# A new order of the units of work on all five engines, with Tanh's table asked for ahead of its wait

### Which function is being tuned?

```python
x = x + _layernorm(L0_attn(_layernorm(x)))   # a scan over 16 states, then gated attention in chunks of 256
x = x + _layernorm(L0_ffn(_layernorm(x)))    # gated feed-forward, 384 hidden
x = x + _layernorm(L1_attn(_layernorm(x)))   # 16 heads of 8, causal over 256
x = x + _layernorm(L1_ffn(_layernorm(x)))    # 2 layers: window attention (8 heads of 64), then GELU feed-forward

# L0_attn
dt, Bm, Cm = split(xn @ xproj_w.T);  dt = softplus(dt @ dt_w.T + dt_b)
h = exp(dt * A) * h + dt * xn * B;  y = sum(h * C) + xn * D_p      # for each token
mx = silu(y);  v = silu(xn @ v_w.T + v_b)
u, z, r, hx = split(mx @ mx_w.T + mx_b)                             # sigmoid on u, silu on z and r
attn = softmax(q @ k.T + bias + mask)
h = silu(hx + (attn @ v) * r @ h_w.T + h_b);  out = residual + u * (h - residual)
# last part of each of the two layers of L1_ffn
a, g = split(layernorm(x) @ w1 + b1);  x = x + (a * gelu(g)) @ w2 + b2
```

### Which lines change?

ORDER is replaced as a whole: the same units stand in another sequence on every engine, and each product has the bank that goes with it. On ScalarE the gate's Tanh is now the first that needs Exp's table, and it stands before the first v and mx Tanh; at the end the three Gelus of half 0's second layer stand after half 1's variance, directly before half 1's. On VectorE both final statistics stand before half 0's last normalize. On GpSimd the zeroing of the query stack comes first, and the fill of the bias block, the values' ones and the rest (zeros) stands after eleven of the other units. On the queue two loads are exchanged. In the code of ScalarE, Tanh's helpers ask for the table before they wait for the product. The diff, cut to the lines around these places:

```diff
--- before.py
+++ after.py
@@ -176,100 +176,101 @@
     "PE": """
...
-        0.g_in.1.0@2 0.g_in.1.2@1 1.l_out.1.1@0 0.a_in.1.1@1 0.a_in.1.2@7 1.f_centre.1@0 0.a_in.1.0@6 1.f_var.1@7 0.f_out.1@1 1.g_in.1.2@0
-        1.g_in.1.1@2 1.g_in.1.0@3 1.a_in.1.2@0 1.a_in.1.1@2 1.a_in.1.0@7 1.f_out.1@0
...
+        1.a_in.1.0@4 1.a_in.1.2@7 1.a_in.1.1@5 0.f_out.1@6 1.f_out.1@7
     """,
     "DVE": """
...
-        1.scan.3 1.scan.2 0.scan.5 1.hc.1 0.scan.4 0.scan.6 0.scan.7 1.scan.1 0.hc.2 1.scan.0 0.scan.8 0.hc.3 0.scan.9 0.hc.4 0.scan.11 1.hc.0
-        0.scan.10 0.hc.5 1.scan.4 1.scan.5 0.scan.13 0.scan.12 0.scan.15 0.hc.6 0.scan.14 0.hc.7 1.scan.7 1.hc.2 1.scan.9 1.scan.6 0.mx 1.hc.3
-        1.scan.8 1.scan.11 1.hc.4 0.z 1.scan.10 1.scan.12 1.scan.13 1.hc.5 1.hc.6 1.scan.14 0.score_max 1.scan.15 1.hc.7 0.v_rows 0.probs 1.mx 1.z 0.r
...
-        0.lo.1.1 1.l_max.1.1.1 1.l_max.1.1.0 0.y1.1.1 1.lo.1.0 0.f_norm.1 1.lo.1.1 1.y1.1.0 1.y1.1.1 0.hh.1.2 0.hh.1.1 0.hh.1.0 1.f_norm.1
-        0.ln_stats.7 1.hh.1.2 1.hh.1.1 1.hh.1.0 0.normed.7 0.out 1.ln_stats.7 1.normed.7 1.out
...
+        0.hc.4 1.scan.4 1.scan.5 0.hc.5 0.scan.12 0.scan.13 0.scan.15 0.scan.14 0.hc.6 1.scan.7 1.scan.6 0.hc.7 1.hc.3 1.hc.2 1.scan.9 1.scan.8 0.mx
+        1.scan.10 1.scan.11 1.normed.0 1.v_rows 0.r 1.hc.4 0.z 1.hc.5 1.scan.12 1.scan.13 1.scan.15 1.hc.6 1.scan.14 0.score_max 1.hc.7 0.v_rows
+        0.probs 1.mx 1.z 0.hr 1.score_max 0.gated 0.ln_stats.1 1.probs 0.normed.1 1.r 1.hr 1.gated 0.fg.0 1.ln_stats.1 0.fg.2 0.fg.1 0.fh.2 0.fh.0
...
+        1.sum_sq.1.0 1.qk_turned.1.1.0 0.l_max.1.1.1 0.l_max.1.1.0 1.qk_turned.1.1.1 0.lo.1.0 1.sum_sq.1.1 1.l_max.1.0.1 1.l_max.1.0.0 0.lo.1.1
+        0.y1.1.0 1.l_max.1.1.1 1.l_max.1.1.0 0.y1.1.1 1.lo.1.0 1.lo.1.1 0.f_norm.1 1.y1.1.0 1.y1.1.1 1.f_norm.1 0.hh.1.0 0.hh.1.2 0.hh.1.1 1.hh.1.0
+        1.hh.1.2 1.hh.1.1 0.ln_stats.7 1.ln_stats.7 0.normed.7 0.out 1.normed.7 1.out
     """,
     "ACT": """
...
-        1.da.7 1.da.4 0.da.11 1.da.5 1.b_rows.4 0.last.3 0.da.13 0.da.12 0.b_rows.7 0.b_rows.6 0.last.5 1.b_rows.5 0.last.4 0.da.15 0.da.14 1.da.9
-        0.last.7 1.da.8 0.mx_tanh 1.da.10 1.b_rows.6 0.last.6 1.da.11 1.da.12 0.z_tanh 1.da.13 1.b_rows.7 0.k_cols 0.v_tanh 1.da.15 2.gate_tanh
-        0.q_cols 1.da.14 0.score_exp 1.mx_tanh 1.v_tanh 0.r_tanh 1.z_tanh 1.r_tanh 1.q_cols 1.k_cols 0.u_tanh 0.probsT 1.score_exp 0.h_tanh 1.u_tanh
-        1.probsT 0.ln_rstd.1 2.mixed 0.ln_rstd.2 0.scaled.2 1.h_tanh 0.fxT 0.fg_tanh.0 0.fg_tanh.2 0.fg_tanh.1 1.ln_rstd.1 2.centred 1.ln_rstd.2
...
-        1.l_exp.1.0.0 0.loT.1.1 1.lpT_b.1.0 1.lpT_a.1.0 1.l_exp.1.1.1 1.l_exp.1.1.0 0.centred_sq.1 1.lpT_b.1.1 1.lpT_a.1.1 0.var_ln.1 1.loT.1.0
-        0.var_rstd.1 0.gelu.1.1 1.loT.1.1 0.gelu.1.2 0.gelu.1.0 1.centred_sq.1 1.var_ln.1 1.var_rstd.1 1.gelu.1.2 1.gelu.1.1 1.gelu.1.0 0.ln_rstd.7
-        1.ln_rstd.7
+        0.rms 0.ln_rstd.0 2.decay 0.xrT 1.rms 0.bc_high 0.sp_abs 1.xrT 0.bc_mid 0.sp_exp 0.sp_ln 1.sp_abs 0.sp_inv 1.sp_exp 1.bc_high 0.b_rows.1
...
+        1.b_rows.5 1.da.8 1.da.9 2.gate_tanh 0.last.6 0.last.7 1.b_rows.6 1.v_tanh 1.da.10 1.da.11 0.mx_tanh 0.v_tanh 1.b_rows.7 1.da.12 1.da.13
+        0.r_tanh 1.da.15 0.z_tanh 1.da.14 0.u_tanh 0.k_cols 0.q_cols 0.score_exp 1.mx_tanh 0.probsT 1.z_tanh 1.k_cols 1.q_cols 0.h_tanh 1.score_exp
+        1.r_tanh 2.mixed 1.u_tanh 0.ln_rstd.1 2.centred 1.probsT 0.ln_rstd.2 0.scaled.2 1.h_tanh 0.fxT 0.fg_tanh.0 0.fg_tanh.1 0.fg_tanh.2
...
+        1.lpT_b.1.1 0.centred_sq.1 1.lpT_a.1.1 1.loT.1.0 0.var_ln.1 0.var_rstd.1 1.loT.1.1 1.centred_sq.1 1.var_ln.1 1.var_rstd.1 0.gelu.1.0
+        0.gelu.1.2 0.gelu.1.1 1.gelu.1.0 1.gelu.1.2 1.gelu.1.1 0.ln_rstd.7 1.ln_rstd.7
     """,
     "POOL": """
-        2.zeros 2.stack_zeros 2.bias_split 0.dbu.1 0.dbu.0 1.dbu.1 0.dbu.2 1.centre 0.dbu.3 1.dbu.0 0.dbu.4 0.dbu.5 1.dbu.2 2.scales 2.halved 1.dbu.3
-        0.dbu.6 0.dbu.7 1.dbu.4 2.bias_operands 1.dbu.5 1.dbu.6 1.dbu.7 2.tables 2.ffw 2.mix 0.centre 0.qk_sum.0.0 0.k_rot.0.0 0.q_rot.0.0
-        0.qk_sum.0.1 0.k_rot.0.1 0.q_rot.0.1 1.qk_sum.0.0 1.q_rot.0.0 1.k_rot.0.0 1.qk_sum.0.1 1.q_rot.0.1 1.k_rot.0.1 0.qk_sum.1.0 0.q_rot.1.0
-        0.k_rot.1.0 0.qk_sum.1.1 0.k_rot.1.1 0.q_rot.1.1 1.qk_sum.1.0 1.q_rot.1.0 1.k_rot.1.0 1.restore 0.restore 1.qk_sum.1.1 1.q_rot.1.1 1.k_rot.1.1
+        2.stack_zeros 2.bias_split 0.dbu.1 0.dbu.0 0.dbu.3 0.dbu.2 0.centre 1.dbu.0 0.dbu.5 1.dbu.1 0.dbu.4 2.zeros 1.dbu.3 1.dbu.2 0.dbu.6 0.dbu.7
+        1.dbu.4 2.scales 2.bias_operands 1.dbu.5 2.halved 1.dbu.6 1.dbu.7 1.centre 2.ffw 2.mix 2.tables 0.qk_sum.0.0 0.k_rot.0.0 0.q_rot.0.0
+        0.qk_sum.0.1 0.q_rot.0.1 0.restore 0.k_rot.0.1 1.qk_sum.0.0 1.q_rot.0.0 1.k_rot.0.0 1.restore 1.qk_sum.0.1 1.k_rot.0.1 1.q_rot.0.1
+        0.qk_sum.1.0 0.k_rot.1.0 0.q_rot.1.0 0.qk_sum.1.1 0.q_rot.1.1 0.k_rot.1.1 1.qk_sum.1.0 1.q_rot.1.0 1.k_rot.1.0 1.qk_sum.1.1 1.k_rot.1.1
+        1.q_rot.1.1
     """,
     "SP": """
-        0.load 2.fetch.2 2.fetch.1 1.load 2.fetch.3 2.fetch.4 2.fetch.8 2.fetch.5 2.fetch.0 2.fetch.6 2.fetch.7 2.fetch.10 2.fetch.9 2.fetch.11
+        0.load 2.fetch.1 2.fetch.2 1.load 2.fetch.3 2.fetch.4 2.fetch.8 2.fetch.5 2.fetch.0 2.fetch.6 2.fetch.7 2.fetch.10 2.fetch.9 2.fetch.11
     """,
@@ -1550,32 +1551,32 @@
                         act.wait_ge(*all_of("scan", [(2 * m - 4,), (2 * m - 3,)]))
                     fn(decayed(n), A(DT), ACT.Exp, scale=col("A_log", n)).then_inc(sem("da"), 1)
 
-                def half_tanh(to, ps, signal):
+                def half_tanh(to, signal, name, *args):
                     table(EXP, GELU)
-                    fn(A(to), ps[:, 0:HALF], ACT.Tanh, scale=0.5).then_inc(signal, 1)
+                    fn(A(to), ready(name, *args)[:, 0:HALF], ACT.Tanh, scale=0.5).then_inc(signal, 1)
 
                 def mx_tanh():
+                    table(EXP, GELU)
                     act.wait_ge(*product("y_sum", STATES // 2 - 1))
-                    table(EXP, GELU)
                     fn(A(MXT), psum[:, bank[half[0], "y_sum", (0,)], 0:HALF], ACT.Tanh).then_inc(sem("mx_tanh"), 1)
 
                 def z_tanh():
-                    half_tanh(ZT, ready("z_in"), sem("z_tanh"))
+                    half_tanh(ZT, sem("z_tanh"), "z_in")
 
                 def r_tanh():
-                    half_tanh(RT, ready("r_in"), sem("r_tanh"))
+                    half_tanh(RT, sem("r_tanh"), "r_in")
 
                 def u_tanh():
-                    half_tanh(UT, ready("u_in"), sem("u_tanh"))
+                    half_tanh(UT, sem("u_tanh"), "u_in")
 
                 def v_tanh():
-                    half_tanh(VT, ready("v"), sem("v_tanh"))
+                    half_tanh(VT, sem("v_tanh"), "v")
 
                 def h_tanh():
-                    half_tanh(HT_, ready("h_out"), sem("h_tanh"))
+                    half_tanh(HT_, sem("h_tanh"), "h_out")
 
                 def fg_tanh(c):
-                    half_tanh(FGT[c], ready("f_gate", c), sem("fg_tanh"))
+                    half_tanh(FGT[c], sem("fg_tanh"), "f_gate", c)
 
                 def score_exp():
                     table(EXP, LOG)
```

More of the change, by code:

```diff
@@ L178 @@
     "PE": """
[L179 to L214, removed]
@@ L215 @@
-        0.g_in.1.0@2 0.g_in.1.2@1 1.l_out.1.1@0 0.a_in.1.1@1 0.a_in.1.2@7 1.f_centre.1@0 0.a_in.1.0@6 1.f_var.1@7 0.f_out.1@1 1.g_in.1.2@0
-        1.g_in.1.1@2 1.g_in.1.0@3 1.a_in.1.2@0 1.a_in.1.1@2 1.a_in.1.0@7 1.f_out.1@0
+        2.dt_fold@0 0.xr_turn@1 0.bc@0 0.dt@1 1.xr_turn@2 0.da_room@3 1.dt@2 1.bc@1 0.b_spread.2@0 0.b_spread.1@5 0.b_spread.3@6 0.c_spread.0@7
+        0.b_spread.0@5 0.b_spread.5@1 0.c_spread.1@5 0.b_spread.4@2 1.b_spread.0@0 1.b_spread.2@6 1.b_spread.1@5 1.da_room@0 0.c_spread.2@7
@@ new lines @@
+        0.y_sum.0@2 0.c_spread.3@5 0.y_sum.1 1.b_spread.3@6 0.b_spread.7@7 0.y_sum.2 1.c_spread.1@5 0.b_spread.6@7 0.y_sum.3 1.c_spread.0@6
+        1.b_spread.5@7 1.b_spread.4@5 0.c_spread.4@6 0.c_spread.5@6 0.y_sum.4 1.y_sum.0@5 0.c_spread.7@6 0.c_spread.6@7 1.y_sum.1 0.y_sum.5
+        1.b_spread.6@3 1.c_spread.2@4 1.v@7 1.c_spread.3@3 0.y_sum.6 1.b_spread.7@6 0.y_sum.7 0.v@3 1.c_spread.4@4 1.y_sum.2 0.r_in@2 0.z_in@6
+        1.y_sum.3 0.u_in@7 1.c_spread.5@2 1.c_spread.6@4 0.score_base@6 1.c_spread.7@2 1.y_sum.4 0.scores 1.y_sum.5 1.y_sum.6 1.y_sum.7
@@ new lines @@
+        1.score_base@6 0.probs_turn@7 1.z_in@5 0.av@7 0.h_out@7 1.scores 1.r_in@5 2.mix_products@0 1.u_in@1 2.centre_products@2 1.probs_turn@7
+        1.av@7 1.h_out@7 0.fx_turn@0 0.f_gate.0@0 0.f_gate.1@1 0.f_gate.2@2 0.f_up.0@7 0.f_up.2@0 0.f_up.1@6 0.f_down@7 2.shift_products@6
+        1.fx_turn@7 1.f_gate.1@7 1.f_gate.2@6 1.f_gate.0@0 0.ax_turn@1 1.f_up.1@2 1.f_up.0@5 1.f_up.2@3 0.q_in@6 0.k_in@7 1.f_down@5
+        0.select_queries.2@6 0.select_queries.0@0 0.select_keys.2@7 0.select_keys.1@1 0.select_keys.3@6 0.select_keys.0@7 1.ax_turn@1
@@ new lines @@
+        0.row_scores.1.2@2 1.k_in@1 0.select_queries.1@7 0.row_scores.1.0@5 1.q_in@0 0.select_queries.3@2 1.select_keys.3@1 0.row_scores.1.1@3
```

(51 more changed lines are left out.)

46 lines of the change are left out of this document (18 added, 28 removed).

### What does the profiler show before the change?

How to read it: one execution, slowest core, us unless ns; L and a number is a source line. 1 busy time by engine, 2 the same in 40 slices (tenths; PEclk the granted TensorE clock), 3 DMA queues, 4 the chain that set the end, 5 groups by cost and what they waited for, 6 DMA issues and landing times.

```text
span 249.3 us, 4873 instructions; the slowest of 8 cores (246.7 to 249.3 us)
## 1 busy us (share of the span) xinstructions
PE 215.3 (86%) x1832; PEld 152.9 (61%) x1832; DVE 170.8 (69%) x374; ACT 181.3 (73%) x448; POOL 85.4 (34%) x108
## 2 busy tenths in 40 slices
...
DMA packets 4427, 10.34 MB, mean 41 GB/s; under 512 B 611, under 2 KB 2612, under 8 KB 4276
## 3 DMA queue, kind: packets, MB, share of 16 engines
...
## 4 chain that ended last, share of the span: by engine, by line
PE 55%; DVE 25%; ACT 12%; issue 4%; POOL 3%; DMA 1%; DVEq 0%; POOLq 0%; ACTq 0%
PE psum L578 9%; DVE neg_max L1284 9%; PE psum L913 6%; DVE area L1189 4%; PE psum L1003 4%; PE psum L983 3%; PE psum L970 3%; PE psum L879 3%; PE psum L917 3%; DVE area L1195 2%; PE psum L949 2%; POOL area L1870 2%; PE psum L760 2%; ACT area L1632 2%; PE psum L808 2%
## 5 line engine op out<-in xcount | busy, mean ns | idle before, releaser
L1879 POOL TENSOR_TENSOR area<-area 128x512 f32<-128x512 f32 x8 | 10.2, 1272 | 119.1 <-DVE area L1336 119.1
L578 PE MATMUL psum<-early,area 128*128 128x128 f32 x198 | 30.4, 286 | 2.4 <-DVE area L1306 1.0
L578 PEld LDWEIGHTS psum<-early,area 128*128 128x128 f32 x198 | 23.0, 145 | 11.3 <-issue 4.2
L1632 ACT ACTIVATE area<-psum 128x1024 f32<-128x1024 f32 (+1 forms) x24 | 20.7, 879 | 12.5 <-PE psum L864 9.5
L1870 POOL TENSOR_TENSOR area<-area 128x512 f32<-128x512 f32 x16 | 20.1, 1269 | 10.2 <-DVE area L1189 4.6
L1284 DVE TENSOR_REDUCE neg_max<-psum 128x2 f32<-128x768 f32 (+3 forms) x22 | 23.1, 1123 | 0.1
L1416 ACT ACT_TABLE_LOAD x15 | 19.2, 1283 | 3.9 <-PE psum L680 1.7
L657 PE MATMUL psum<-bc_parts,bcst 96*128 96x256 bf16 x64 | 13.6, 326 | 8.1 <-ACT area L1541 4.7
L1686 ACT ACTIVATE area<-psum,lmax 128x128 f32<-128x128 f32 x64 | 18.0, 387 | 0.1
L680 PE MATMUL psum<-area,early 128*128 128x256 f32 x64 | 17.2, 397 | 0.0
L913 PE MATMUL psum<-wts,shifted_x 128*128 128x512 f32 x32 | 16.2, 608 | 0.9 <-DVE shifted_x L1315 0.9
...
## 6 DMA issues: line engine op xcount, KB each, us to landing
...
```

Of the source, the lines that this page charges most:

```text
L578: ins = nc.tensor.transpose(ps[:, j * 128:(j + 1) * 128], src[:, j * 128:(j + 1) * 128], ident)
L1632: fn(head_probs(g, jk).rearrange("p i e n -> p e i n"), ps, ACT.Exp).then_inc(sem("exps"), 1)
```

### How fast was the old version?

| what | before |
|---|---|
| median of 3 runs | 250.93 us (250.58 to 251.15) |
| the profiled execution: time, span of its slowest core | 251.09 us, 249.3 us |
| TensorE busy (weight loads apart) | 215.3 us, 86% |
| VectorE busy | 170.8 us, 69% |
| ScalarE busy | 181.3 us, 73% |
| GpSimd busy | 85.4 us, 34% |
| table loads on ScalarE | 15, 19.2 us together, 1.28 us each |
| chain that ended last | TensorE 55%, VectorE 25%, ScalarE 12% |
| mean granted TensorE clock of the cores | 0.947 to 0.998 |

### Faster or slower?

Run time went up by 1.6%.

| | before | after |
|---|---|---|
| median | 251.01 us (4 runs, 250.58 to 251.15) | 254.97 us (4 runs, 254.69 to 255.18) |
| ratio to before | | 1.016 (95% interval 1.0142 to 1.0177) |
| spans of the cores in the profiled execution | 246.7 to 249.3 us | 250.9 to 252.9 us |
| TensorE, VectorE, ScalarE, GpSimd busy | 215.3, 170.8, 181.3, 85.4 us | 217.6, 170.6, 179.0, 85.1 us |
| table loads | 15 | 13 |

A forecast was written before the change was run, and what follows sets the result against it. It took dependences between the halves to bound the stretches it read, TensorE nearest to full, so only waits could go. 250.9 - 1.0 - 0.6 (early table loads) + 0.6 (final norms meeting) = 249.9 us, range 247.3 to 252.3.

The forecast's parts named there:

- the many other exchanges: Units elsewhere in the order moving banks and buffers by a place or two: mean effect taken as zero, with wide spread.
- The price of the end: At the kernel's end both halves' final norms meet; half of half 0's hides behind the second rstd, so 0.6 us added.
- its strongest way to the other side: Half 0's late last Gelus put both f_out products and final norms in a row: 252.0 us; slower overall given 0.29.
- The two table loads saved at the end: Half 0's Gelus behind half 1's variance cut loads from 15 to 13; ScalarE time beside a TensorE chain, counted as nothing.
- The gain of the early request: ScalarE asking for tables before waiting on products: 1.0 us at half 1's h_out plus 0.6 us at half 0's state sum.
- The load behind half 0's state sum: ScalarE's table load after a 1.7 us wait: hidden entirely, but VectorE had scans meanwhile, so half counted, 0.6 us saved.
- The 1.0 us in front of half 1's h_out: ScalarE's wait for that product before loading a table, taken to be on the chain: early request saves 1.0 us.
- nearest to full: Claim that TensorE comes closest to being busy throughout: 19.4 of 24 us between 74 and 98 us, 28.4 of last 33.
- The later fill of the bias block: On GpSimd, the fill sits behind other products; biases aren't needed until the first v product, so it costs nothing.

### Why was the prediction wrong?

It forecast 249.9 us, a gain of 1.1 us, and held 247.3 to 252.3 us for likely. The kernel took 254.97 us against 251.01, 1.6% more. The main cause is twofold. In the scan stage TensorE waits for PSUM banks, idles, is put on the lower clock level, and then holds VectorE up. At the end both halves' last products and final norms stand in a row. With both repaired at once, by products added to fill the idle time and by the old order of the end, the kernel took 0.999 (0.9958 to 1.0021) of the time before, where the unaltered changed kernel took 1.0121 (1.0054 to 1.0187) on the same chip. How the loss is shared between the two is less firm, as each repair alone ran on another chip than the changed kernel: with the added products alone it took 1.008 of the time before, with the old end alone 1.0072, against 1.016 and 1.0121 of the changed kernel on two other chips. In the traces the two are worth 1.6 us and 2.2 us.

**That the many other exchanges have a mean of zero failed, and it was the largest miss.** With the new order only up to the end of the scan, and everything behind it old, the kernel took 1.0103 of the time before, 2.6 us more. The prediction read the stretches from 74 us on and the last 33 us, and put no price on the scan stage, where the new order moves most and where VectorE had been busy for 32.9 of 34 us. In that stage the new order starts scanning 4.2 us sooner (15.7 against 19.9 us) and ends 3 to 4 us later (55.2 to 56.5 against 52.3 us). Somewhat less than half of that is the clock: with the added products the lower level was gone on all eight cores, and the stage ended 1.6 us sooner, of 3.6 us on the mean of the cores. Between 32 and 36 us TensorE on core 4 is busy 1.31 us, against 3.34 us before, because three spreads of rows of B and C wait 2.7 us in all for their bank. Its granted clock then falls from 2.4 to 1.2 GHz for 3.4 or 6.8 us on every core, at 34 to 42 us, where the state sums stand ahead of the spreads that ScalarE and VectorE wait for. The Trainium skill, page "TensorE: Matmul & The Clock Gate", section "HAM oscillation — how this bites in real kernels", describes this chain of events for a kernel that waits for DMA: the engine idles between groups of products, is throttled, and the next group starts slow. The traces agree for these waits, with PSUM banks in the place of the DMA (the longest of the three was 1.4 us); they don't for a longer one at the stage's start, 6.0 us, behind which the clock stayed up on all cores of this execution.

**The rest of the scan stage's loss was not isolated by a run.** With the added products the stage still ended 2.0 us later than before on the mean of the cores, 1.5 us on core 4 (53.8 against 52.3 us). Up to that point VectorE on core 4 is busy for 0.95 us more than before (45.12 against 44.17 us) and idle for 0.5 us more. In the idle time stands one wait for a state sum that the order before doesn't have, ahead of a product with C (start, us, what, idle ahead of it; the changed kernel has it too, as 1.2 us):

```profile
27.48 0.69 DVE L1204 TENSOR_TENSOR area<-area,psum 128x512 f32<-128x512 f32 x1 [1.15 <-PE psum L689]
```

In the busy time the trace shows two parts, which together are more than the 0.95 us, so that others must have become less. Two more products of an activation with its input (half 1's v and half 0's r, 0.74 us together) stand ahead of the last product with C; this is work done early, and about 1 us is in fact won between the stage and the last Gelu. And half 1's first normalize now stands beside a GpSimd product, and takes 1.57 us for its two instructions, where they took 0.59 us. VectorE and GpSimd on core 4 of the changed kernel:

```profile
48.76 1.57 DVE L1116 TENSOR_SCALAR area<-x_res,mv,rstd 128x128 f32<-128x128 f32 x2
50.25 0.74 DVE L1200 SCALAR_TENSOR_TENSOR area<-area,psum 128x256 f32<-128x256 f32 x2
```

```profile
48.98 1.26 POOL L1871 TENSOR_TENSOR area<-area 128x512 f32<-128x512 f32 x1 [0.34 <-DVE area L1190]
```

The normalize's second instruction, begun at 49.0 us, ends at 50.33 us, just behind GpSimd's product, which ends at 50.24 us. The Trainium skill, page "SBUF — State Buffer", section "Who interferes with whom", says that in VectorE's two-port modes, which this kind of instruction can enter, the two engines need the same pair of ports, and one of them holds it for its whole instruction while the other stands still. The trace agrees here; no kernel was run that moves the normalize alone.

**The price of the end was mis-sized: 0.6 us was added, and it cost 2.2.** The prediction saw that the final norms would meet, and that came true: from the last product's end to the output's last addition the chain took 0.4 us more (2.9 against 2.5 us). What it left out of the sum was TensorE. Before, half 0's last product group (2.34 us) ran while ScalarE worked at half 1's variance. With half 0's Gelus held back until that variance was done, TensorE had nothing to do at that time, and half 0's group came behind the Gelus, directly ahead of half 1's. From the last Gelu's start to the last product's end it is 5.4 us instead of 3.6. So 1.8 us came from the products and 0.4 us from the norms. The prediction wrote this down as its strongest way to the other side, at 1.4 us of products and 1.2 of norms (its terms give 251.9 us, where it says 252.0), and gave it too little weight. The measured time lies 3 us above even that, as the scan stage isn't in it.

**The two table loads saved at the end were worth nothing that shows, as forecast.** ScalarE's busy time fell from 181.3 to 179.0 us. With the old end and all 15 loads back, the kernel got faster by 0.9% (1.0072 against 1.016), not slower; no run gave back the loads alone.

**The gain of the early request was mis-sized: 1.6 us was counted, and with that edit alone the kernel took 0.9988 (0.9974 to 1.0001) of the time before, 0.3 us less.** The load behind half 0's state sum is indeed hidden, and Tanh starts 1.34 us sooner, but the next activation then waits 0.87 us for a VectorE scan. The 1.0 us in front of half 1's h_out were read from the slowest core, where this wait stood in a stretch at half clock (65.9 to 72.7 us). On five of the eight cores of the same execution the same load had no wait ahead of it; core 4:

```profile
68.51 1.28 ACT L1416 ACT_TABLE_LOAD   x1
69.81 0.38 ACT L1555 ACTIVATE area<-psum 128x256 f32<-128x256 f32 x1
```

And the load at 74.39 us that the prediction took from the chain for that of h_out was another one, of the logarithm's table for the norm behind it; the one of h_out stood at 69.53 us, and the chain doesn't pass through it. So the step from a row to a unit of the program was wrong, and the 1.0 us was not on the path. A smaller misreading: TensorE was called nearest to full between 74 and 98 us, where ScalarE was busier (20.1 of 24 us against 19.4).

**The later fill of the bias block cost nothing that shows**, as forecast: it ran at 29.5 to 30.6 us, and the first product that needs the biases stood behind other TensorE work at 43.3 us.
